# Attention probabilities as the stationary operand of the value product, row sums as one more value column, and a loop ordered step by step

## The edit

The products are turned round. For every key tile and each of the four 128-query tiles, the 128x128 tile of `Ph` is loaded as the stationary operand and 129 columns stream past it (the low part of the values, the high part, a column of ones); then the tile of `Pl` with 65 columns (the high part and the ones). The result has the queries on the partitions, and the sum stands in column 128 beside the products. At a block's end VectorE inverts the sums, adds the two value parts, multiplies, TensorE transposes the result (a job "turn"), VectorE copies it, and one output product of two matmuls covers both heads. ScalarE's copy of the products, VectorE's copy of the sums and the four DMAs that moved them are gone. The loop is ordered by single steps, with products four steps behind the scores. Maxima are whole 128-row matmuls throughout (before, some ran as two halves of 64 rows, side by side). VectorE now splits the shift itself, where GpSimd did. Ahead of the loop the output weights `GG` take two banks and not four.

```diff
 WARM_WAIT = 3
 SCORE_ROWS = DK + 2
-SUM_ROWS = DK
-SHIFT_MOVES = SUM_MOVES = 4 * 16
+SHIFT_MOVES = 4 * 16
 GEN_BANKS = 4
 HANDED_RING = 8
 MAX_BANKS = 3
-UNITS_PER_CYCLE = 4
+UNITS_PER_STEP = 2
 EARLY = 2
 CATCH_UP = 4
-SHIFT_STAGES = 3
+SHIFT_STAGES = 5
 STAGES_PER_UNIT = 2
-SHIFTS_AHEAD = 4
 HEAD_COLUMNS = EMBED + 2
 FOLD_PAIRS = 3
-TAIL_CYCLE = 1 + -(-(BLOCKS * UNITS - AHEAD - CATCH_UP) // UNITS_PER_CYCLE)
+TAIL_STEP = EARLY + -(-(BLOCKS * UNITS - AHEAD - CATCH_UP) // UNITS_PER_STEP)
 
...
                     nc.scalar.activation(warm[:, :], ident[:, 0:1], ACT.Exp)
-            for cycle in range(1, CYCLES + 1):
-                if cycle < CYCLES:
-                    probabilities(2 * cycle)
-                    probabilities(2 * cycle + 1)
-                if block_ends(cycle):
-                    copy_products(cycle // CPB - 1)
-                if cycle == CYCLES:
-                    nc.scalar.activation(warm[:, :], ident[:, 0:1], ACT.Silu)
+            for t in range(EARLY, STEPS):
+                probabilities(t)
+            nc.scalar.activation(warm[:, :], ident[:, 0:1], ACT.Silu)
...
+                    done = total(shift[:, :], tops[:, g, :, 1:3])
+                elif stage == 3:
                     if g >= 2:
 
-                        dve.wait_ge(shift_ready, g - 1)
-                    done = total(shift[:, :], tops[:, g, :, 1:3])
-                done.then_inc(shift_found if stage == SHIFT_STAGES - 1 else shift_chain, 1)
+                        dve.wait_ge(shift_written, SHIFT_MOVES * (g - 1))
+                    done = nc.vector.tensor_scalar(shift_parts[:, 0, :], shift[:, :], 1.0 / SHIFT_UNIT, None, ALU.mult)
+                elif stage == 4:
+                    done = nc.vector.scalar_tensor_tensor(shift_parts[:, 1, :], shift[:, :], 1.0 / SHIFT_UNIT,
+                                                          shift_parts[:, 0, :], ALU.mult, ALU.subtract)
+                done.then_inc(shift_ready if stage == SHIFT_STAGES - 1 else shift_chain, 1)
...
+            def normalise_products(g):
 
                 dve.wait_ge(product_done, SPB * (g + 1))
-                nc.vector.tensor_copy(sums, SUMB[DK:P, :]).then_inc(sums_copied, 1)
+                if g >= 1:
+
+                    dve.wait_ge(job_free, JOB_INDEX["turn", g - 1] + 1)
+                nc.vector.reciprocal(rsum[:, :], products[:, :, 2 * DK]).then_inc(sums_inverted, 1)
+                nc.vector.tensor_reduce(U_added.rearrange("p a s d -> p (a s) d"), products[:, :, 0:2 * DK].rearrange(
+                    "p q (r d) -> p q d r", r=2), AXX, ALU.add).then_inc(u_added, 1)
+                dve.wait_ge(sums_inverted, g + 1)
+                dve.wait_ge(u_added, g + 1)
+                nc.vector.tensor_tensor(U.rearrange("p s a d -> p a s d"), U_added, rsum[:, :].rearrange(
+                    "p (a s) -> p a s", a=2).unsqueeze(3).to_broadcast([P, 2, 2, DK]), ALU.mult
+                                        ).then_inc(u_normalised, 1)
 
             for what, i in VECTOR_BEFORE:
                 around(what, i)
+
...
@@ -1015,18 +932,16 @@
 
             def job(kind, n):
                 full = job_banks[JOB_INDEX[kind, n] % 2]
+                dve.wait_ge(job_full, JOB_INDEX[kind, n] + 1)
                 if kind == "max":
-                    dve.wait_ge(job_full, JOB_INDEX[kind, n] + 1)
                     last = maximum(*n, full)
+                elif kind == "turn":
+                    last = nc.vector.tensor_copy(UT, full[:, 0:OWN])
                 elif kind == "out":
-
-                    dve.wait_ge(sums_moved, SUM_MOVES * (n + 1))
-                    link(nc.vector.reduce_sum(qsum[:, :], moved_sums[:, :, :].rearrange("p r t -> p t r"), AXX))
-                    link(nc.vector.reciprocal(rsum[:, :], qsum[:, :]))
                     if n == 0:
                         dve.wait_ge(x_biased, OWN_TILES)
-                    dve.wait_ge(job_full, JOB_INDEX[kind, n] + 1)
-                    last = add_products(full)
+                    last = nc.vector.tensor_tensor(X[:, 0:OWN_TILES, :], full[:, 0:OWN].rearrange(
+                        "p (u e) -> p u e", u=OWN_TILES), X[:, 0:OWN_TILES, :], ALU.add)
                 last.then_inc(job_free, 1)
 
...
+                g, js = divmod(s, SPB)
                 if s == 0:
-                    pe.wait_ge(gen_free[2], last_uses(TENSOR_BEFORE)[2])
+                    for bank in (2, 3):
+                        pe.wait_ge(gen_free[bank], last_uses(TENSOR_BEFORE)[bank])
                     for b in range(NTB):
                         wait_emptied(pe, "V", b)
+                    pe.wait_ge(const_ready, 6)
+                if js == 0 and g >= 1:
+
+                    pe.wait_ge(sums_inverted, g)
+                    pe.wait_ge(u_added, g)
                 pe.wait_ge(exp_done, s + 1)
                 if s in ROUNDED_LATE:
                     pe.wait_ge(rounded, ROUNDED_LATE.index(s) + 1)
-                if js == 0 and s >= SPB:
-
-                    pe.wait_ge(u_copied, s // SPB)
-                for k in range(KPS):
-                    nc.tensor.matmul(UB, TT[:, KPS * js + k, :, :].rearrange("p a d -> p (a d)"),
-                                     Ph[:, s % RING, QB * k:QB * (k + 1)], start=js == 0 and k == 0, stop=False,
-                                     skip_group_check=True)
-
-            def products_lo_and_sums(s):
-
-                js = s % SPB
-                if s == 0:
-                    pe.wait_ge(gen_free[3], last_uses(TENSOR_BEFORE)[3])
-                    pe.wait_ge(const_ready, 6)
                 if s < STEPS - 1:
                     pe.wait_ge(lo_ready, s + 1)
                     if s in SHARED:
                         pe.wait_ge(lo_share_ready, SHARED.index(s) + 1)
-                if js == 0 and s >= SPB:
-
-                    pe.wait_ge(sums_copied, s // SPB)
-                for k in range(KPS):
-                    first, final = js == 0 and k == 0, js == SPB - 1 and k == KPS - 1
-                    if s == STEPS - 1:
-                        pe.wait_ge(lo_share_ready, len(SHARED) + k)
-                    hi, lo = (part[:, s % RING, QB * k:QB * (k + 1)] for part in (Ph, Pl))
-                    for n in range(2):
-                        rows = slice(32 * n, 32 * (n + 1))
-                        nc.tensor.matmul(UB[rows, :], TT[:, KPS * js + k, 0, rows], lo, start=False, stop=final,
-                                         skip_group_check=True)
-                    for n, part in ((2, hi), (3, lo)):
-                        last = nc.tensor.matmul(SUMB[32 * n:32 * (n + 1), :], ones16[:, :], part, start=first,
-                                                stop=final)
-                last.then_inc(product_done, 1)
+
+            def products_of(s, k):
+
+                js = s % SPB
+                if s == STEPS - 1:
+                    pe.wait_ge(lo_share_ready, len(SHARED) + k)
+                first, final = js == 0 and k == 0, js == SPB - 1 and k == KPS - 1
+                tile = KPS * js + k
+                for q in range(TPB):
+                    at = QB * k + P * q
+                    nc.tensor.matmul(products[:, q, 0:VALUE_COLUMNS], Ph[:, s % RING, at:at + P],
+                                     TT[:, tile, 0:VALUE_COLUMNS], start=first and q % 2 == 0, stop=False,
+                                     skip_group_check=True)
+                    last = nc.tensor.matmul(products[:, q, DK:VALUE_COLUMNS], Pl[:, s % RING, at:at + P],
+                                            TT[:, tile, DK:VALUE_COLUMNS], start=False, stop=final,
+                                            skip_group_check=True)
+                if k == KPS - 1:
+                    last.then_inc(product_done, 1)
 
             def keep_warm(bank, count):
...
-            for cycle in DOUBLE_CYCLES[:-1]:
-                t, s = 2 * cycle, 2 * cycle - 2
-                scores(t)
-                find_maxima(cycle, "first scores")
-                scores(t + 1)
-                find_maxima(cycle, "second scores")
-                products_hi(s)
-                find_maxima(cycle, "first product")
-                products_hi(s + 1)
-                find_maxima(cycle, "second product")
-                scores(t + 2)
-                find_maxima(cycle, "third scores")
-                products_hi(s + 2)
-                find_maxima(cycle, "third product")
-                scores(t + 3)
-                find_maxima(cycle, "fourth scores")
-                products_hi(s + 3)
-                find_maxima(cycle, "fourth product")
-                for n in range(4):
-                    products_lo_and_sums(s + n)
-                find_maxima(cycle, "remainders")
...
+            for t in range(EARLY, STEPS):
+                s, units = t - LAG, units_of(t)
+                scores_may_begin(t)
+                score_half(t, 0)
+                for unit in units[:1]:
+                    job("max", unit)
+                score_half(t, 1)
```

(146 more changed lines are left out.)

165 lines of the change are left out of this document (25 added, 140 removed), and 2 rows, old and new, of the table SCALAR_BEFORE.

## The computation

```python
x = x + 0.5 * ffn(layernorm(x))
q, k, v = (x̂ @ w @ fc_w + fc_b for each), x̂ = layernorm(x)     # 16 heads of 64
attn = softmax(einsum("bihd,bjhd->bhij", q, k) / 8)             # 2048 x 2048 a head
out = einsum("bhij,bjhd->bihd", attn, v)
x = x + out.reshape(b, n, 1024) @ fco_w + fco_b
x = x + 0.5 * ffn(layernorm(x))        # silu(x @ wg.T) * (x @ wu.T) @ wd.T, hidden 384
```

## Where the time went without the edit

| | before |
|---|---|
| time, median of 3 runs | 233.97 us (233.82 to 234.09) |
| span of the profiled execution | 231.7 us (its 8 cores: 230.7 to 231.7) |
| TensorE matmul busy | 215.7 us, 93% |
| ScalarE busy | 180.8 us, 78% |
| GpSimd busy | 169.2 us, 73% |
| VectorE busy | 157.3 us, 68% |
| chain that ended last | PE 50%, POOL 14%, DVE 11%, ACT 8%, issue 8%, DMA 5% |
| granted TensorE clock | 0.999 to 1.000 of full speed on every core |

### One profiled run, no edit

One profiled execution on the slowest core, in us unless ns is written; L12 is line 12 of the kernel. 1 busy time (PEld: TensorE's weight loads), 2 busy tenths in 40 slices (PEclk: granted clock), 3 DMA queues, 4 the chain that ended last, 5 costly groups with the idle time before them and its releaser, 6 DMA issues.

```text
span 231.7 us, 4400 instructions; the slowest of 8 cores (230.7 to 231.7 us)
## 1 busy us (share of the span) xinstructions
PE 215.7 (93%) x1544; PEld 112.2 (48%) x1544; DVE 157.3 (68%) x364; ACT 180.8 (78%) x247; POOL 169.2 (73%) x157
## 2 busy tenths in 40 slices
PE   7789899999899989999999999999999999999774
PEld 7757467657533333443453453353345334434463
DVE  2389985999876837676864955856685456767552
ACT  3189869888889788789969969978996997888301
POOL 6436485271969987999889898898988987875210
DMA  5880000122100000000000000000000000000000
GB/s 138 218 178 4 0 3 3 34 57 59 24 14 0 0 3 1 0 0 4 1 0 3 1 0 3 0 5 2 0 2 3 0 1 0 3 2 3 0 0 23
DMA packets 15239, 4.59 MB, mean 20 GB/s; under 512 B 9241, under 2 KB 15026, under 8 KB 15218
## 3 DMA queue, kind: packets, MB, share of 16 engines
q1 hardware_dynamic: 14274, 3.73, 8.4%
q10 hardware_dynamic: 944, 0.59, 0.9%
HBM read 3.09 MB, written 0.13 MB: 14 GB/s over the span
## 4 chain that ended last, share of the span: by engine, by line
PE 50%; POOL 14%; DVE 11%; ACT 8%; issue 8%; DMA 5%; SPq 2%; POOLq 0%; DVEq 0%; ACTq 0%
POOL Pl L569 13%; PE banks L1404 8%; PE banks L1333 5%; DVE pm L887 5%; PE banks L1334 5%; PE banks L1380 4%; PE banks L1139 4%; PE banks L1132 4%; ACT work L773 4%; PE banks L1212 4%; DMA X<-in_z 3%; PE banks L1111 3%; PE banks L1362 2%; ACT Ph L763 2%; PE banks L1147 2%
## 5 line engine op out<-in xcount | busy, mean ns | idle before, releaser
L569 POOL TENSOR_TENSOR Pl<-work,Ph 128x1024 f16<-128x1024 f32 (+1 forms) x63 | 126.0, 2024 | 18.0 <-ACT work L773 13.6
L887 DVE TENSOR_REDUCE pm<-banks 128x1 f32<-128x512 f32 x128 | 83.1, 686 | 32.5 <-PE banks L1147 20.9
L763 ACT ACTIVATE Ph<-banks,scales 128x1024 f16<-128x1024 f32 x59 | 66.6, 1130 | 15.7 <-PE banks L1334 15.7
L773 ACT ACTIVATE work<-banks,scales 128x1024 f32<-128x1024 f32 x63 | 71.3, 1132 | 4.6 <-POOL Pl L569 2.9
L1333 PE MATMUL banks<-QQ,KK 128*128 128x512 f16 x128 | 48.7, 381 | 4.3 <-DMA QL<-shift_parts 1.6
L1334 PE MATMUL banks<-QL,K 66*128 66x512 f16 x128 | 48.6, 380 | 0.0
L1380 PE MATMUL banks<-Ph,TT 128*128 128x512 f16 x128 | 37.2, 378 | 0.3 <-DVE Ph L1038 0.3
L1139 PE MATMUL banks<-KK,QQ 128*128 128x512 f16 x90 | 32.9, 380 | 1.2 <-DVE pm L887 0.5
L1404 PE MATMUL banks<-Pl,TT 128*32 128x512 f16 x256 | 31.0, 381 | 0.6 <-POOL Pl L569 0.6
L1407 PE MATMUL banks<-Ph,ones 128*32 128x512 f16 x128 | 30.9, 381 | 0.0
L1407 PE MATMUL banks<-Pl,ones 128*32 128x512 f16 x128 | 30.9, 381 | 0.0
(11 more groups left out here) (169 smaller groups left out, 305.9 us busy)
## 6 DMA issues: line engine op xcount, KB each, us to landing
X<-in_z SPq DMA_DIRECT2D x4, 256.0 KB, 7.7
fo_u<-in_fco_w SPq DMA_DIRECT2D x1, 512.0 KB
QQ<-QQ SPq DMA_DIRECT2D x16, 32.0 KB, 1.9
QL<-shift_parts SPq DMA_DIRECT2D x28, 0.5 KB, 2.1
moved_sums<-fo_u SPq DMA_DIRECT2D x28, 1.0 KB, 2.0
fq<-in_fcq_w SPq DMA_DIRECT2D x1, 256.0 KB, 3.9
fk<-in_fck_w SPq DMA_DIRECT2D x1, 256.0 KB, 4.6
fv<-in_fcv_w SPq DMA_DIRECT2D x1, 256.0 KB, 5.2
```

The costliest lines, as they stand in the source:

```text
L569: nc.gpsimd.tensor_tensor(Pl[:, t % RING, part], Pf[:, t % 2, part], Ph[:, t % RING, part], ALU.subtract).then_inc(lo_ready, 1)
L763: nc.scalar.activation(Ph[:, t % RING, :].rearrange("p (k q) -> p k q", k=KPS), scores, ACT.Exp, scale=scales[:, 2:3])
L773: nc.scalar.activation(Pf[:, t % 2, :].rearrange("p (k q) -> p k q", k=KPS), scores, ACT.Exp, scale=scales[:, 2:3]).then_inc(exp_done, 1)
L887: return nc.vector.reduce_max(pm[:, block_ % 2, tile, chunk:chunk + 1], full, AXX)
```

## Measured

New time over old: 1.078, so slower.

| | before | after |
|---|---|---|
| time, median | 234.03 us (233.82 to 235.17, 4 runs) | 253.52 us (251.45 to 257.20, 4 runs) |
| ratio to the kernel before | | 1.078 (95% interval 1.070 to 1.087) |
| span of the profiled execution | 231.7 us | 249.3 us |
| TensorE matmul busy | 215.7 us, 93% | 212.5 us, 85% |
| VectorE busy | 157.3 us, 68% | 183.4 us, 74% |

A forecast was written before the change was run, and what follows sets the result against it. TensorE was taken to bound the loop: scores 0.87, products 0.90, maxima 0.43, turning and output 0.09 make 2.29 us a step against 2.35. Some 50 steps gain 2.5 us, fewer weight banks perhaps 0.5: 231.0 us, range 227.0 to 238.0.

The forecast's parts named there:

- TensorE sets the pace of the loop before: Attention loop before the change, 80 to 200 us: TensorE bounds a step of 2.35 us, with ScalarE and GpSimd waiting.
- The term for the turned products: TensorE in the loop after: 16 small products a step at 0.056 us each, 0.90 us against 0.86 before.
- the worst case named: Short products in the loop come every 0.065 us, load not fully hidden; a step takes 2.43 us, time near 238 us.
- The step that failed was the one on VectorE: At a block's end, VectorE's work of about 1.5 us was to fit behind the next scores and maximum.
- the 2.29 us forecast: Loop step after the change: TensorE's scores, products, maxima, turning and output sum to 2.29 us.
- little waiting on top: Loop after: hardly any waits beyond TensorE's 2.29 us a step, as scores come evenly and products lag four steps.
- the whole forecast gain: Loop: some 50 steps gain 0.05 us each, 2.5 us in all; ahead of it perhaps another 0.5 us.
- The 0.5 us from two banks of output weights fewer: Ahead of the loop: two banks of output weights fewer may gain another 0.5 us.

## Review

### Why the prediction was wrong

The prediction was 231.0 us, in a range of 227.0 to 238.0, with 0.64 for faster; the kernel took 253.5 us and was 7.8% slower (1.078 of the kernel before).

The main cause of the measured outcome: two VectorE instructions of four elements a partition, the split of the shift into two float16 parts, which the change moved there from GpSimd. While GpSimd runs its subtractions for the remainders `Pl`, about 2.1 us each, back to back, each of the two is held until the running subtraction ends: 1.35 and 1.48 us as a rule, where the shortest took 0.17 and 0.16. VectorE works in order, so the inversion of the sums, and with it the product banks, and the maxima behind it came late; TensorE stood for 19.2 us between 75 and 200 us, where it was 3.1 before, and its clock fell to 1.2 GHz behind some of the gaps. With nothing but the split put back on GpSimd the changed kernel took 227.5 us, 0.974 of the kernel before and not 1.078, which is some 24 us less. With the split moved to VectorE and nothing else changed, the kernel before took 244.0 us, 10.3 more. With the split on GpSimd, two spare VectorE instructions of that kind whose results nobody reads brought the changed kernel to 258.0 us; two spare reductions in their place left it at 227.1.

Step by step:

- That TensorE sets the pace of the loop before was read rightly: 2.35 us a step, ScalarE and GpSimd waiting. In the changed kernel with the split back on GpSimd a step took 2.22 us, set by GpSimd.
- The term for the turned products was mis-sized. They were put at 16 x 0.056 = 0.90 us a step, with the load of the stationary setting the distance behind 65 columns as behind 128. A pair of 129 and 65 columns took 0.09 us, eight pairs 0.70. The inference came from float32 matmuls, and float16 ones didn't follow it. It was mis-sized on the cautious side, as was the worst case named, 0.065 us for each product and 238 us: at full clock the products came 0.044 us apart on average.
- The step that failed was the one on VectorE: "VectorE's work at a block's end, about 1.5 us, fits behind the next scores and maximum". The 1.5 us are about what inversion, sum and multiplication take when GpSimd leaves VectorE alone (0.17, 0.65 and 0.43 us); the split of the shift isn't named, though the diff moves it and the shift becomes known in the same step in which a block is normalised. In the trace after, VectorE is taken up from 137.1 to 143.0 us, 5.9 us, which is over two steps of the 2.29 us forecast. No wait of VectorE on GpSimd was counted.
- With it failed "little waiting on top", on which the whole forecast gain hung: the sum put TensorE's own work of a step at 2.29 us after against 2.2 before, so only fewer waits could make the kernel faster. From 80 to 200 us a step took 2.79 us, and the waits that TensorE's matmuls show from 75 to 200 us, 19.2 us, are all on VectorE.
- The loss has two parts that overlap, so they aren't to be added. TensorE's waits grew from 3.1 to 19.2 us from 75 to 200 us. And the mean granted clock of 0.945 over 249.3 us means, as an estimate, about 27 us at half the clock (0.055 / 0.5 x 249.3), which costs up to 14 us. How the 24 us divide between them wasn't tried, nor which part of the change makes the split cost 24 us where it costs 10.3 in the kernel before.
- The 0.5 us from two banks of output weights fewer didn't come: the first exponential begins at 64.73 us in both profiled executions.
- The direction would have held without that move: turned products, new order and everything else of the change, with the split on GpSimd, gave 227.5 us, 0.974 of the kernel before and 6.2 us less where 3 were forecast. That is inside the range, but not by the forecast's sum: the products took 0.2 us a step less than it said, and GpSimd and not TensorE set the pace. From 80 to 200 us that gain shows as ScalarE's wait for scores, 13.8 us before and 9.6 there, and as GpSimd's idle time, 12.3 and 7.3 us.

### What to carry to other kernels

When a change moves an instruction to VectorE, ask what GpSimd is doing at that moment and how many SBUF streams the instruction has: a tiny one with two SBUF inputs can cost as much as GpSimd's whole running instruction (2.12 us for 128x4 here), and in VectorE's order everything behind it pays. The way round in these runs was a reduction (0.16 us), or an operand taken from PSUM (0.69 us for the multiplication, where from SBUF it took up to 1.61), neither of which was held. Where TensorE waits for such a chain with banks that are there once, gaps of 1.1 to 1.5 us can be paid again by a lower clock behind them, as from 142 to 148 us in the changed kernel's trace; behind such gaps from 116 to 124 us the clock stayed.

### What the runs showed of the hardware

- A VectorE instruction of 128x4 took from 0.15 to 2.12 us, by its kind and the moment at which it met GpSimd's 2.1 us subtraction. A tensor_scalar from SBUF to SBUF with one input is held (1.35 us, 0.17 at its shortest) as well as a scalar_tensor_tensor with two (2.12 us, 0.15 at its shortest).
- Taking one held instruction away can lengthen the next: with the multiplication taken from PSUM and no longer held, the second half of the split grew from 1.48 to 2.11 us. TensorE's waits for VectorE stayed as they were, 19.6 us against 19.2, and the time fell by some 4 us.
- Float16 products with a new 128x128 stationary each took, at the full granted clock, 0.055 us to the next start with 129 columns and 0.03 us with 65. The Trainium skill, TensorE: Matmul & The Clock Gate, section "Back-to-back issue gap", gives about 81 ns for each matmul of 128 columns in a stream with loads; here the measured 0.055 us decides.
